# State-space loop: skip product formed by GpSimd for four channel blocks at once, added by VectorE in one instruction

**Profiler page.** The page is one execution under the profiler, slowest core; times in us unless marked ns, Lnnn a source line. Parts: engine busy times, 40 slices in busy tenths (PEclk is TensorE's granted clock), DMA queues, the critical chain, the costliest instruction groups (busy, mean ns, idle before and its releaser), DMA issues. The chain is left out here.

```text
span 3296.5 us, 50055 instructions
## 1 busy us (share of the span) xinstructions
PE 2782.7 (84%) x16112; PEld 2206.1 (67%) x16112; DVE 2200.8 (67%) x3777; ACT 1649.5 (50%) x3284; POOL 1356.7 (41%) x1263
## 2 busy tenths in 40 slices
PE   6988998999889719991479999999999972888898
PEld 5666766666667519991358888888888851555598
DVE  5666556566665327664579999999999968333354
ACT  4434444344343204440357877777777741334443
POOL 3545556556464230003126666666666642000100
PEclk9999999999999859995689999999999985999899
DMA  4000000000000132322322333333333221222222
GB/s 145 1 7 6 17 8 1 22 7 1 13 1 1 50 127 97 113 69 62 98 72 98 122 113 107 117 116 104 120 110 110 94 87 38 64 65 71 82 102 90
DMA packets 168553, 224.63 MB, mean 68 GB/s; under 512 B 12384, under 2 KB 137312, under 8 KB 163424
## 3 DMA queue, kind: packets, MB, share of 16 engines
q1 hardware_dynamic: 165216, 213.02, 19.5%
q0 software_dynamic: 3072, 8.39, 0.8%
HBM read 178.38 MB, written 42.99 MB: 67 GB/s over the span
## 5 line engine op out<-in xcount | busy, mean ns | idle before, releaser
L759 POOL TENSOR_TENSOR attn_probs<-attn_probs,attn_rinv 128x1024 f32<-128x1024 f32 (+6 forms) x256 | 355.7, 1396 | 312.7 <-DVE attn_rinv L609 303.5
L687 ACT ACTIVATE attn_probs<-attn_score,attn_nmax 128x1024 f32<-128x1024 f32 (+6 forms) x256 | 213.7, 835 | 242.0 <-DVE attn_nmax L604 235.6
L502 PE MATMUL attn_score<-attn_kT,attn_qT 128*128 128x512 f32 (+3 forms) x1248 | 309.7, 377 | 15.8 <-ACT attn_probs L687 15.4
L483 PE MATMUL attn_bank<-attn_pT,attn_V 128*128 128x512 f32 (+3 forms) x832 | 318.2, 534 | 0.9 <-ACT attn_pT L564 0.9
L751 POOL TENSOR_TENSOR attn_rs<-attn_raw,attn_in_rope 64x512 f32<-64x512 f32 x160 | 238.9, 1493 | 191.2 <-ACT attn_raw L664 184.9
L1826 ACT ACTIVATE ssm_decay<-ssm_decay,ssm_tab 128x128 f32<-128x128 f32 x1024 | 312.2, 392 | 0.0
L512 PE MATMUL attn_tbank<-main_ident,attn_probs 128*128 128x128 f32 x1376 | 206.5, 284 | 85.1 <-DVE attn_pT L562 67.7
L483 PEld LDWEIGHTS attn_bank<-attn_pT,attn_V 128*128 128x128 f32 x832 | 159.8, 196 | 151.8 <-issue 131.2
L502 PEld LDWEIGHTS attn_score<-attn_kT,attn_qT 128*128 128x128 f32 x1248 | 217.9, 191 | 54.2 <-issue 10.5
L1743 PE MATMUL ssm_ybank<-ssm_wout,ssm_yg 128*128 128x256 f32 x1024 | 245.5, 383 | 2.5 <-issue 2.5
L512 PEld LDWEIGHTS attn_tbank<-main_ident,attn_probs 128*128 128x128 f32 x1376 | 161.5, 145 | 124.0 <-issue 52.7
(11 more groups left out here) (283 smaller groups left out, 6214.1 us busy)
## 6 DMA issues: line engine op xcount, KB each, us to landing
ssm_decay<-sums_rows SPq DMA_DIRECT2D x128, 512.0 KB, 3.7
ssm_eacb<-decay_rows SPq DMA_DIRECT2D x224, 128.0 KB, 3.1
ffn_w_in<-moe_w_dram SPq DMA_DIRECT2D x16, 1024.0 KB, 6.1
logit_rows<-soft_logits SPq DMA_DIRECT2D x32, 512.0 KB, 3.2
comb_logits<-logit_rows SPq DMA_DIRECT2D x16, 1024.0 KB, 4.8
moe_in<-disp_zeros SPq DMA_DIRECT2D x4, 1280.0 KB, 8.5
ffn_rows<-moe_in SPq DMA_DIRECT2D x8, 640.0 KB, 7.1
moe_out<-ffn_result SPq DMA_DIRECT2D x8, 640.0 KB, 6.4
```

The lines of the kernel that those rows point to most:

```text
L483: last = nc.tensor.matmul(out[:, q0:], V[b][:, j, :], pT[c][:, j, q0:], start=(j == 0), stop=(j == nb - 1))
L502: last = nc.tensor.matmul(score[u % 2][:, c0:c1], qp[:, i * P:(i + 1) * P], kp[:, c0:c1], start=(n == 0), stop=(n == 2))
L687: nc.scalar.activation(probs[u % NP][:, 0:keys_of(i)], score[u % 2][:, 0:keys_of(i)], ACT.Exp, bias=nmax[:, u % NP:u % NP + 1], scale=1.0, ...
L759: nc.gpsimd.tensor_tensor(row, row, rinv[:, u % NP:u % NP + 1].broadcast_to([P, keys_of(i)]), ALU.mult)\
```

**Old kernel.**

| | before |
|---|---|
| median of 3 runs | 3294.28 us |
| profiled execution, its own time | 3298.29 us |
| span of the profile | 3296.5 us |
| granted TensorE clock, mean | 0.925 of full speed |
| PE busy over the span | 2782.7 us (84%) |
| DVE busy | 2200.8 us (67%) |
| ACT busy | 1649.5 us (50%) |
| POOL busy | 1356.7 us (41%) |
| `add_skip` instructions (L1920) | 512, first start 1697.4 us, last 2696.5 us |

**Task.**

```python
H_, P_, N_, G_, K_, CH_ = (64, 64, 128, 1, 4, 32)
INTER = H_ * P_                                   # 4096 channels
hBC = silu(conv(hBC) + conv_b)
hs, Bmat, Cmat = split(hBC)
D_res = D[:, None] * xh                           # the skip product: x times one number per head
xh = xh * dt[..., None]
...
Y_diag = einsum('bclhn,bcshn,..->bclhp', M, xc)   # product inside a chunk
Y_off = einsum('bclhn,bchpn,bhcl->bclhp', Cc, states, state_decay)
y = (Y_diag + Y_off).reshape(b, s, H_, P_) + D_res
yg = y * silu(gate)
var = mean(yg * yg, axis=-1, keepdims=True)
return (norm_w * (yg * rsqrt(var + EPS))) @ out_proj_w.T
```

**Modification.** Before, `add_skip` did four `scalar_tensor_tensor` instructions on VectorE, each of 128x128 elements: PSUM block = x block times the skip number of the channel, plus the PSUM block. After, GpSimd forms x times skip for all four blocks in one `tensor_tensor` of 128x512 into a tile `skipped` in SBUF, one step ahead, behind its two weighings of x, and VectorE adds that tile to the bank in one `tensor_tensor` of 128x512. The tile has one buffer: GpSimd writes it for step k+1 once VectorE has done the add of step k (`t3_done`). GpSimd's sums of squares are now made in place in `sq` in place of a tile `tmp` of their own, in the same three instructions. The wait for `skip_ready` is new on GpSimd ahead of the loop.

```diff
-        sq, tmp = mem.sb("sq", [P, GC, P]), mem.sb("tmp", [P, 2, P])
+        skipped = mem.sb("skipped", [P, GC, P])
+        sq = mem.sb("sq", [P, GC, P])
@@ VectorE
                 def add_skip(k):
                     dve.wait_ge(diag_done, k.n + 1)
-                    for c in range(GC):
-                        out = dbank[k.j][:, c * P:(c + 1) * P]
-                        d = skip[:, bass.ds(k.g * GC + c, 1)]
-                        last = v.scalar_tensor_tensor(out, xct[k.i // HC][:, c, k.a * P:(k.a + 1) * P], d, out, ALU.mult, ALU.add)
-                    last.then_inc(t3_done, 1)
+                    dve.wait_ge(skipped_done, k.n + 1)
+                    both = dbank[k.j][:, :].rearrange("p (c t) -> p c t", c=GC)
+                    v.tensor_tensor(both, both, skipped[:, :, :], ALU.add).then_inc(t3_done, 1)
@@ GpSimd
+                def skip_x(k):
+                    pool.wait_ge(xc_done, (k.half + 1) * GC)
+                    wait(pool, t3_done, k.n)
+                    pool.sem_inc(absorbed_pool, 1)
+                    v.tensor_tensor(skipped[:, :, :], xct[k.i // HC][:, :, k.a * P:(k.a + 1) * P],
+                                    skip[:, bass.ds(k.g * GC, GC)].unsqueeze(2).broadcast_to([P, GC, P]), ALU.mult).then_inc(skipped_done, 1)
@@
                 def sum_squares(k):
                     pool.wait_ge(sq_done, k.n + 1)
-                    v.tensor_tensor(tmp[:, :, :], sq[:, 0:2, :], sq[:, 2:4, :], ALU.add).then_inc(half_done, 1)
+                    v.tensor_tensor(sq[:, 0:2, :], sq[:, 0:2, :], sq[:, 2:4, :], ALU.add).then_inc(half_done, 1)
                     pool.wait_ge(half_done, k.n + 1)
-                    v.tensor_tensor(tmp[:, 0, :], tmp[:, 0, :], tmp[:, 1, :], ALU.add).then_inc(fold_done, 1)
+                    v.tensor_tensor(sq[:, 0, :], sq[:, 0, :], sq[:, 1, :], ALU.add).then_inc(fold_done, 1)
                     pool.wait_ge(fold_done, k.n + 1)
-                    v.tensor_tensor(acc[:, k.i, :], acc[:, k.i, :], tmp[:, 0, :], ALU.add).then_inc(sr_done, 1)
+                    v.tensor_tensor(acc[:, k.i, :], acc[:, k.i, :], sq[:, 0, :], ALU.add).then_inc(sr_done, 1)
@@
                             step_x(k.later(1))
                             if not k.later(1).final:
                                 weigh_x(k.later(1))
+                            skip_x(k.later(1))
@@
                 weigh_x(Step(0, 0, 0))
+                pool.wait_ge(skip_ready, 1)
+                skip_x(Step(0, 0, 0))
```

More of the change, by code:

```diff
@@ L1516, in mamba_loop_stage @@
                  "m_done off_done t1_done diag_done t3_done yg_done sq_done half_done fold_done sr_done acc_set st_done sd_done "
-                 "s_added out_done y_added wout_ready absorbed_act absorbed_sp").split()
+                 "s_added out_done y_added wout_ready absorbed_act absorbed_sp skipped_done absorbed_pool").split()
         (consts_in, wx_arrived, wg_arrived, wxh_done, wxl_done, wgh_done, wgl_done, skip_ready, xp_done, tap_done, inner,
@@ L1520, in mamba_loop_stage @@
          m_done, off_done, t1_done, diag_done, t3_done, yg_done, sq_done, half_done, fold_done, sr_done, acc_set, st_done, sd_done,
-         s_added, out_done, y_added, wout_ready, absorbed_act, absorbed_sp) = (mem.sem(n) for n in names)
+         s_added, out_done, y_added, wout_ready, absorbed_act, absorbed_sp, skipped_done, absorbed_pool) = (mem.sem(n) for n in names)
         rows_in, eac_in, tab_in, wout_in = ([mem.sem(f"{n}{i}") for i in range(2)]
```

**Predicted.** The prediction took TensorE to bound the loop, with VectorE close behind. It summed 3 us in the last half and 5 us ahead of it to a gain of 8 us, and forecast 3286 us, range 3272 to 3299.

**Effect.** Change in run time: +0.28%.

| | before | after |
|---|---|---|
| median (9 runs each) | 3296.64 us | 3304.23 us |
| ratio, 95% interval | | 1.0028 (1.0017 to 1.0038) |
| span of the profile | 3296.5 us | 3302.4 us |
| VectorE instructions / busy | 3777 / 2200.8 us | 3393 / 2199.2 us |
| GpSimd busy | 1356.7 us | 1518.2 us |

The account below looks back on a forecast made before the run.

Parts of the forecast that it names:

- TensorE bounds the steady loop: State-space loop: TensorE busy 296.84 of 300 us, VectorE 287.39; most of VectorE's 54 us saving can't reach the end.
- The add costs 0.70 us in place of 1.12: VectorE's skip add: four instructions of 1.12 us together become one of 0.70, saving 0.42 us a step, 54 over 128.
- The gain that reaches the end, 8 us: Whole kernel: of some 18 us at most, 3 us and 5 us reach the end, together 8 us.
- 3 us in the last half group: End of the loop, where no convolution runs: eight steps give back 0.42 us each, 3 us.
- 5 us, half of TensorE's idle time ahead of it: Loop up to 2650 us: TensorE idle about 10 us in 950, of which half, 5 us, is gained.
- GpSimd has room, and the product fits ahead of the state scaling: GpSimd in the loop: 99.9 of 300 us free; 128 products of about 1.05 us fit ahead of the state scaling.
- Contention: GpSimd's new product meets VectorE's mask product in SBUF; named as the price, with no size in the 8 us sum.
- the way to a slower kernel: Mask product: overlap costing VectorE 0.5 us or more each; 0.1 us net a step makes 3307 us; chance of slower 0.10.
- The row that the prediction took for its sign: Profile row for contention: the same 128x256 GpSimd sum took 0.73 us once, 1.71 us while VectorE worked from SBUF.

**Why the prediction was wrong.**

The change made the kernel 0.28% slower (ratio 1.0028, 1.0017 to 1.0038; 3304.23 against 3296.64 us), where 3286 us, a gain of about 8 us, was forecast. The main cause is contention between GpSimd and VectorE in SBUF. GpSimd's new product (x times skip, 128x512) reads SBUF and runs right ahead of and into VectorE's mask product (the decays times a matrix of the chunk, 128x1024, once a step), which reads both of its operands from SBUF; in 85 of the 128 steps the mask product waits until the new product ends, and in 29 more (5 before the change) until a weighing of x ends. Its mean went from 1230 to 1598 ns. With the product left out and all else kept, the kernel took 3281.47 us (ratio 0.9964); with two memsets at the same place, which occupy GpSimd as long but read nothing, 3282.73 us (0.9966). So the reading costs 20 to 21 us (1.0028 less 0.9966 or 0.9964, of 3295 us), and the rest of the change gains 11 to 12.

Point by point:

- **TensorE bounds the steady loop, so most of VectorE's saving can't reach the end: right.** With the product out of the way the fourth, sixth and seventh of the loop's eight groups of 16 steps took 124.6 to 124.8 us (before 124.8 to 124.9), and TensorE idled no less than before, 3.95 us in 300 against 3.16.
- **The add costs 0.70 us in place of 1.12: right.** It took 692 ns.
- **The gain that reaches the end, 8 us: never reached the end; what the cheaper add gives alone is near it, with its parts wrong.** It was put together from 3 us in the last half group and 5 us, half of TensorE's idle time ahead of it, taken as 10 us from the rate of the steady stretch; from 1700 to 2650 us TensorE was in fact idle 15.8 us (busy 934.20 of 950). With nothing charged for the product it was 12 us by the medians. In the profiles the loop accounts for 8.6 us of it (989.7 in place of 998.3 us): 6.5 us in the last group, 2.7 us in the first, and nearly nothing from the steady stretch. Of the 6.5 us the last eight steps, taken at 3 us, gave 4.4, and the steps ahead of them, in which the convolution runs out, 2.1. What the medians have beyond the loop's 8.6 us no run assigns; with the memsets the loop took 987.7 us, 10.6 less than before.
- **GpSimd has room, and the product fits ahead of the state scaling: right.** Its wait for the new state fell from 115.2 to 51.0 us. The two memsets occupied GpSimd from 2003.17 to 2004.38 us of their timeline, longer than the product, and cost nothing. That the product fits GpSimd's time was taken as if it fitted VectorE's too.
- **Contention: this is the step that failed.** The prediction named contention, and the very instruction that it would hit, and then put it at nothing in the sum; as the way to a slower kernel it asked for 0.5 us or more on each mask product, more than the 0.42 us saved. It measured 0.37 us a mask product in the steady stretch (1598 less 1230 ns) and some 0.05 us a step on the convolution's last instruction (1649 less 1559 ns, every second step). Over the loop the mask products took 47.8 us more and the convolution's last instructions 5.1 us more. That is nearly all of the 54 us saved, so VectorE's busy time came out even (2200.8 and 2199.2 us). The size could have been read off the trace of the kernel before: the product starts when the add ends and runs 1.04 us, and the gating product, 0.6 us from start to start, stands between, so 0.4 us and more of it falls into the mask product wherever GpSimd starts it at once, and in 85 of 128 steps it did hold the mask product up; and five mask products of that trace that started behind a weighing of x took 1.52 to 1.77 us in place of 1.22. The row that the prediction took for its sign, a GpSimd sum of 1.71 us in place of 0.73, shows the other order: there VectorE's instruction, the convolution's last, had started first (at 2009.64 us, the sum at 2009.88), and GpSimd paid.
- **An even exchange on VectorE was not an even exchange for the kernel.** The way to a slower kernel asked for a net loss on VectorE, and none was needed. What is saved lies ahead of the mask product's wait for ScalarE's exponential, and what is paid lies behind it. That wait grew from 8.2 us in 13 cases to 21.3 us in 43 over the loop. The wait alone costs nothing: with the product left out it was 25.3 us in 53 cases, and the kernel was faster. But it can take up a part of the saving, while the longer mask product still delays the new state and the decay scaling, which TensorE's next products need: TensorE's waits for them grew from 9.7 to 10.4 and from 8.2 to 11.3 us, and its idle time in 300 us of the steady stretch from 3.16 to 6.02. This account is argued from the order of the instructions; how the 10 us that the loop became longer divide, no run shows.
- **The same product without the saving costs twice as much.** With the four old instructions put back on VectorE and GpSimd's product kept but unused, the kernel took 3335.69 us, 41 us above the kernel before: VectorE, busy 294.26 us in 300, had next to no time left to take the stretch up.
- **Which engine's lateness matters was settled by a delay.** With the same product started only once the mask product had ended, the kernel took 3294.61 us (0.9998 of before): more waiting on GpSimd, less time in all, and no gain over the kernel before. With the product halved it took 3286.93 us (0.9982), so the price follows the product's length.

The Trainium skill states the rule that bears on this: in "SBUF — State Buffer", section "Who interferes with whom", a VectorE instruction with two SBUF inputs contends with a GpSimd instruction that reads SBUF, and not with one that only writes it. The traces agree in both halves: 1.66 us beside the product, 1.22 us beside a memset. The same section has it that one with at most one SBUF input does not contend outside the two-port modes; the gating product, one operand in PSUM, took 691 ns before and after.

**What to carry to other kernels.**

Before moving elementwise work from VectorE to GpSimd, list which VectorE instructions take both operands from SBUF and lay the new GpSimd instruction beside them in the timeline: where GpSimd's starts first, the time by which the two would overlap is what VectorE pays, and here it came to all that the move had saved. Room in GpSimd's own busy time says nothing of that. A saving ahead of a wait for another engine and a cost of the same size behind it need not cancel, so add them up along the chain and not along the engine.

**What the runs showed of the hardware that was not expected.**

- A GpSimd instruction that reads SBUF stops a VectorE instruction with two SBUF operands that starts after it, until it ends: in 343 of 344 meetings with the mask product the stretch was the shared time less 0.12 to 0.15 us, for GpSimd instructions of 0.46 to 1.05 us.
- The other order stretches GpSimd's instruction: in the kernel after the product took 1.03 to 1.05 us in the 93 steps in which it started ahead of the mask product, or at the same hundredth of a us, and ran into it. It took 1.99 us on average, at most 2.11, in the 32 in which the mask product had started before it; in one of these, 0.01 us apart, it kept its 1.04 us and the mask product took 2.13.
- Writing alone cost nothing: a GpSimd memset of 128x512 took 0.53 us beside the mask product or apart from it, and 48 mask products that started with up to 0.52 us of a memset still to run took 1.21 to 1.23 us.
